# Values products of two heads at once, into two PSUM banks, in an attention and feed-forward layer on one core

## What was changed

The values products are made for two heads at once, at the end of each odd slot. The two heads' probabilities lie side by side in `pt_hi` (now twice as large) and `pt_lo`, and the context of the pair lies in banks 6 and 7, query tiles 0 and 1 of both heads in bank 6, 2 and 3 in bank 7. The context is evacuated in the even slot behind, in four pieces on ScalarE and four on VectorE. `vals` has one buffer in place of two and is fetched for a whole batch in its third slot. The key projection has no bank of its own any more: it is a turn, behind the third slot of a batch, and the two turn banks are 4 and 3. The output tiles come one slot later, and a few value turns and weight pieces move to other slots.

```diff
-            def pv(head, par):
-                k = head // HPG
-                pe.wait_ge(v_landed[k % 2], 16 * QT * (k // 2 + 1))
-                pe.wait_ge(ctx_split, START + head)
-                n = 0
-                for pt, done, halves in ((pt_hi[:, :], pt_hi_done, (0, 1)), (pt_lo[:, par, :], pt_split, (0,))):
+            def pv(pair):
+                pe.wait_ge(v_landed, 16 * QT * (2 * pair // HPG + 1))
+                pe.wait_ge(ctx_split, START + 2 * pair)
+                for part, (pt, done, halves) in enumerate(((pt_hi, pt_hi_done, (0, 1)), (pt_lo, pt_split, (0,)))):
+                    moving = pt[:, :, :].rearrange("p h (a c) -> p h a c", a=4)
                     for j in range(QT):
                         if j < 2:
-                            pe.wait_ge(done, START + head * 2 + j + 1)
-                        moving = in_quarters(pt, 32 * PAIRS[j], 32 * (PAIRS[j] + QT - j))
+                            pe.wait_ge(done, START + pair * 4 + 2 + j + 1)
                         for half in halves:
-                            last = mm(in_quarters(ps[:, CTX_BANK, :], 32 * j, P),
-                                      vals[:, k % 2, half, j * P:(j + 1) * P], moving, start=n == 0, stop=n == 3 * QT - 1)
-                            n += 1
-                last.then_inc(ctx_ready, 1)
+                            for bank in (0, 1)[j // 2:]:
+                                i = max(j, 2 * bank)
+                                width = 32 * (2 * bank + 2 - i)
+                                of = 32 * (PAIRS[j] + i - j)
+                                to = ps[:, CTX_BANK + bank, :].rearrange("p (h a c) -> p h a c", h=2, a=4)
+                                last = mm(to[:, :, :, 2 * 32 - width:], vals[:, half, j * P:(j + 1) * P],
+                                          moving[:, :, :, of:of + width], start=part + half + j == 0,
+                                          stop=part == 1 and j == 2 * bank + 1)
+                last.then_inc(ctx_ready, 2)
...
-            def ctx_low(head, b, h):
-                dve.wait_ge(ctx_hi, START + head + 1)
-                hi, lo = mid_of(b, h)
-                low(in_fours(lo), by_query(ps[:, CTX_BANK, :]), in_fours(hi)).then_inc(ctx_split, 1)
+            def ctx_low(pair, b, h):
+                for half in (0, 1):
+                    dve.wait_ge(ctx_hi, START + 4 * pair + 2 * half + 2)
+                    for par in (0, 1):
+                        hi, lo = mid_of(b, h + par)
+                        last = low(in_fours(lo, half), ctx_of(half, par), in_fours(hi, half))
+                        if half:
+                            last.then_inc(ctx_split, 1)
...
                     for p in late[head]:
                         free_bank(p)
+                    if n % 2 == 0 and head > 2:
+                        ctx_low(head // 2 - 2, done_b, done_h)
                     if g > G - 2:
                         gap_ffn(n)
                     reciprocal(head, par, 0)
                     reciprocal(head, par, 1)
                     divide(head, par, 0)
                     divide(head, par, 1)
                     if n < N - 1 or g < G - 1:
                         next_q(g, n)
...
-                    if h == 3:
-                        if b < B - 1:
-                            next_k(g, b)
...
-                    if n >= 2:
-                        ctx_low(head - 2, done_b, done_h)
...
+        for g, b in [(g, b) for g in range(G) for b in range(B)][1:]:
+            behind[(g * B + b) * HPG - 2].append(("k", g, b))
         for k in range(G * B - 1):
-            s = k * HPG + HPG + 2
+            s = k * HPG + HPG + 3
             amid[s].append(("out", k, 0))
-            amid[s + 1].append(("out", k, 1))
-            behind[s + 1].append(("out", k, 2))
-            (amid[s + 2] if k < G * B - 2 else behind[s + 1]).append(("out", k, 3))
+            if k < G * B - 2:
+                amid[s + 1].append(("out", k, 1))
+                behind[s + 1].append(("out", k, 2))
+                amid[s + 2].insert(0, ("out", k, 3))
...
@@ TensorE, the slot
                     for p in amid[g * N + n]:
                         take_turn(p)
-                    if n >= 2 or g > 0:
-                        pv(g * N + n - 2, n % 2)
-                    if h == 1:
-                        if b < B - 1:
-                            x_of(b + 1)
...
-                            k_project(b + 1)
...
                     for p in behind[g * N + n]:
                         take_turn(p)
+                    if n % 2 and 1 < g * N + n < G * N - 1:
+                        pv((g * N + n - 3) // 2)
```

More of the change, by code:

```diff
@@ L103, in layer @@
         kt = sb("kt", [P, 2, S], F32R)
-        with nc.sbuf_tensor("t_4", [P, 2, 2, S], F32) as t_4:
-            pass
-        vals = sb("vals", [P, 2, 2, S], F32R)
+        vals = sb("vals", [P, 2, S], F32R)
         stage = sb("stage", [P, 2, 2, S], F32R)
         probs = sb("probs", [P, PW])
-        pt_hi = sb("pt_hi", [P, PW], F32R)
+        with nc.sbuf_tensor("before_t_4", [P, PW], F32), nc.sbuf_tensor("t_4", [P, 2, S], F32) as t_4:
+            pass
+        pt_hi = sb("pt_hi", [P, 2, PW], F32R)
         with nc.sbuf_tensor("before_work", [P, PW], F32), nc.sbuf_tensor("work", [P, 5, S], F32) as work:
@@ L165, in layer @@
         behind = {s: [] for s in range(G * N)}
[L166 to L169, removed]
+        for b, t, s, at in ((0, 1, 0, behind), (0, 2, 0, behind), (0, 3, 0, behind), (1, 0, 1, amid), (1, 1, 1, behind),
+                            (1, 2, 2, amid), (1, 3, 3, amid), (2, 0, 4, amid), (2, 1, 4, behind), (2, 2, 5, behind),
+                            (2, 3, 8, behind), (3, 0, 9, amid), (3, 1, 9, behind), (3, 2, 12, behind),
+                            (3, 3, 13, amid)):
             at[s].append(("v", b, t))
+        for g, b in [(g, b) for g in range(G) for b in range(B)][1:]:
+            behind[(g * B + b) * HPG - 2].append(("k", g, b))
         for k in range(G * B - 1):
-            s = k * HPG + HPG + 2
+            s = k * HPG + HPG + 3
             amid[s].append(("out", k, 0))
-            amid[s + 1].append(("out", k, 1))
-            behind[s + 1].append(("out", k, 2))
-            (amid[s + 2] if k < G * B - 2 else behind[s + 1]).append(("out", k, 3))
-        for kt_, s, at in ((0, 12, behind), (1, 13, amid), (2, 13, behind), (3, 14, behind)):
+            if k < G * B - 2:
+                amid[s + 1].append(("out", k, 1))
+                behind[s + 1].append(("out", k, 2))
+                amid[s + 2].insert(0, ("out", k, 3))
+            else:
+                behind[s] += [("out", k, t) for t in (1, 2, 3)]
+        for kt_, s, at in ((0, 12, behind), (1, 13, amid), (2, 14, amid), (3, 14, behind)):
             at[(G - 1) * N + s].append(("x", 0, kt_))
@@ L281, in layer, with ctx_of, in_fours @@
         t3 = b_of(0, 3)
-        t4 = vals[:, 0, :, :], vals[:, 1, :, :], t_4[:, 1, :, :]
+        t4 = vals[:], pt_hi[:, 1, 0:2 * S].rearrange("p (k c) -> p k c", k=2), t_4
         quad_sil = [sil[:, 0, :], hid[0], sil[:, 1, :], hid[1]]
-        QUAD_UP, QUAD_GATE = (3, 0, 7, 4), (5, 2, 7, 4)
+        QUAD_UP, QUAD_GATE = (0, 1, 3, 4), (5, 2, 3, 4)
         def in_quarters(ap, lo, hi):
             return ap.rearrange("p (a c) -> p a c", a=4)[:, :, lo:hi]
[L292 to L297, removed]
+        def ctx_of(half, par):
+            return ps[:, CTX_BANK + half, par * 2 * P:(par + 1) * 2 * P].rearrange("p (a i r) -> p i a r", a=4, i=2)
+        def in_fours(ap, half):
+            return ap[:, half * 2 * P:(half + 1) * 2 * P].rearrange("p (i a r) -> p i a r", a=4, i=2)
         aside = nc.dram_tensor("aside", (2, P, PW), F32).ap()
@@ L309, in layer @@
         v_sent = [[sem(f"v_sent{b}{t}") for t in range(QT)] for b in range(B)]
-        v_landed = [sem(f"v_landed{p}") for p in range(2)]
+        v_landed = sem("v_landed")
         x_landed = [[sem(f"x_landed{b}{k}") for k in range(KT)] for b in range(B)]
@@ L432, in now_of @@
         def now_of(g):
-            return {5: (2, 3)} if g else {4: (0, 1), 5: (2, 3)}
+            return {6: (2, 3)} if g else {4: (0, 1), 5: (2, 3)}
         def end_of(g):
-            return {4: (0, 1)} if g else {}
-        then = {10: (0,), 12: (1,), 13: (2,), 14: (3,), 15: (4,)}
+            return {5: (0, 1)} if g else {}
+        then = {11: (0,), 12: (1,), 13: (2,), 14: (3,), 15: (4,)}
         def staged(piece):
@@ L523, in fetch_v, with send @@
                     sp.wait_ge(v_sent[b][t], 16)
[L524 to L529, removed]
+                sp.wait_ge(ctx_ready, START + k * HPG)
+                sp.dma_start(vals[:, :, t * P:(t + 1) * P].bitcast(F32),
+                             v_aside[b][:, :, t, g * P:(g + 1) * P]).then_inc(v_landed, 16)
+            def send(head, pairs, par):
                 sp.wait_ge(turn_landed[par], 16 * TURNS * (pairs + 1))
@@ L534, in turn, with read_back @@
```

(84 more changed lines are left out.)

76 lines of the change are left out of this document (24 added, 52 removed).

## What the kernel has to compute

```python
q = einsum('bsh,he->bse', x, w_q)              # 4 groups x 4 heads x 128
k, v = split(einsum('bsh,he->bse', x, w_kv))   # 4 groups x 128 each
scores = q . k * 128 ** -0.5, causal           # 64 heads (16 x batch 4), 512 x 512
probs  = softmax(scores)
ctx    = probs @ v
x = layernorm(x + ctx @ w_dense)
wu, wg, wd = (ternary_quant(w) for w in (W_up, W_gate, W_down))
x = layernorm(x + (silu(x @ wu.T) * (x @ wg.T)) @ wd.T)
```

## Baseline

| | |
|---|---|
| median of 3 runs | 1043.83 us |
| the profiled execution | 1042.3 us, its span 1040.4 us |
| TensorE busy | 1027.5 us (99%), 4966 matmuls |
| VectorE busy | 792.1 us (76%) |
| ScalarE busy | 510.2 us (49%) |
| GpSimd busy | 477.9 us (46%) |
| granted TensorE clock | 0.998 of full |
| attention slots, about | from 44 us to 690 us |

### One profiled run, no edit

The page is one execution under the profiler, slowest core; times in us unless marked ns, Lnnn a source line. Parts: engine busy times, 40 slices in busy tenths (PEclk is TensorE's granted clock), DMA queues, the critical chain, the costliest instruction groups (busy, mean ns, idle before and its releaser), DMA issues.

```text
span 1040.4 us, 15274 instructions
## 1 busy us (share of the span) xinstructions
PE 1027.5 (99%) x4966; PEld 870.4 (84%) x4966; DVE 792.1 (76%) x2153; ACT 510.2 (49%) x1170; POOL 477.9 (46%) x370
## 2 busy tenths in 40 slices
PE   8999999999999999999999999999999999999997
PEld 7878888888888888888888888888888878888885
DVE  6676767788888888888888999876466696478776
ACT  6465555556556556555545455552422441342443
POOL 5254224334343433433524645441379675667632
PEclk9999999999999999999999999999999999999999
DMA  7887776767665666666565455511021012011013
GB/s 263 252 293 231 210 222 204 213 199 222 205 192 169 189 187 192 200 195 182 161 195 162 145 172 156 164 44 41 1 82 41 1 40 72 11 40 42 11 41 121
DMA packets 95806, 149.89 MB, mean 144 GB/s; under 512 B 9200, under 2 KB 60400, under 8 KB 95728
## 3 DMA queue, kind: packets, MB, share of 16 engines
q1 hardware_dynamic: 88816, 136.35, 43.1%
q10 hardware_dynamic: 6912, 12.59, 4.0%
HBM read 94.37 MB, written 54.53 MB: 143 GB/s over the span
## 4 chain that ended last, share of the span: by engine, by line
PE 91%; DVE 3%; DMA 2%; POOL 2%; issue 1%; SPq 0%; ACT 0%; POOLq 0%; DVEq 0%; ACTq 0%
PE ps L1592 67%; PE ps L1626 11%; PE ps L1810 10%; PE ps L1729 1%; DMA v_aside<-stage 1%; PE ps L1648 1%; POOL raw L698 1%; POOL work L806 1%; DVE work L1450 1%; DMA probs<-in_w_v 1%; DMA fraw<-in_w_gate 0%; POOL work L800 0%; DVE mid_lo L1149 0%; PE ps L1731 0%; DVE raw L1474 0%
## 5 line engine op out<-in xcount | busy, mean ns | idle before, releaser
L674 POOL TENSOR_TENSOR pt_lo<-pt_lo,pt_hi 128x512 fp32r<-128x512 f32 (+1 forms) x128 | 200.1, 1586 | 274.7 <-ACT pt_hi L936 273.3
L1042 ACT ACTIVATE probs<-probs,negmax 128x128 f32<-128x128 f32 (+3 forms) x256 | 141.9, 557 | 175.5 <-DVE negmax L1325 175.5
L1592 PE MATMUL ps<-xt_hi,wa_lo 128*128 128x512 f32 x352 | 137.7, 391 | 0.0
L1298 DVE STREAM_TRANSPOSE turned<-probs 128x256 f32<-128x256 f32 (+1 forms) x384 | 133.7, 379 | 5.2 <-DMA aside<-turned 3.0
L1592 PE MATMUL ps<-xt_lo,wa_hi 128*128 128x512 f32 x352 | 137.6, 391 | 0.0
L1592 PE MATMUL ps<-xt_hi,wa_hi 128*128 128x512 f32 x352 | 137.3, 390 | 0.0
L1320 DVE CUSTOM_DVE_ANT_0 probs<-ps,mask 128x256 f32<-128x256 f32 (+2 forms) x192 | 103.3, 552 | 2.1 <-issue 0.5
L698 POOL TENSOR_SCALAR raw<-fraw,nthr 128x512 f32<-128x512 f32 x48 | 85.6, 1787 | 34.8 <-issue 14.2
L1592 PE MATMUL ps<-wd_hi,mid_hi 128*128 128x512 f32 x256 | 100.7, 393 | 0.0
L1592 PE MATMUL ps<-wd_hi,mid_lo 128*128 128x512 f32 x256 | 99.7, 389 | 0.0
L1592 PE MATMUL ps<-wd_lo,mid_hi 128*128 128x512 f32 x256 | 99.6, 389 | 0.0
(11 more groups left out here) (236 smaller groups left out, 2361.7 us busy)
## 6 DMA issues: line engine op xcount, KB each, us to landing
aside<-turned SPq DMA_DIRECT2D x64, 640.0 KB, 3.0
pt_lo<-aside SPq DMA_DIRECT2D x256, 160.0 KB, 3.2
v_aside<-stage SPq DMA_DIRECT2D x16, 512.0 KB, 5.0
vals<-v_aside SPq DMA_DIRECT2D x64, 128.0 KB, 3.8
resid<-in_x_t SPq DMA_DIRECT2D x16, 256.0 KB, 5.4
raw<-in_w_q SPq DMA_DIRECT2D x16, 256.0 KB, 4.1
fraw<-in_w_up ACTq DMA_DIRECT2D x16, 256.0 KB, 3.8
raw<-in_w_dense SPq DMA_DIRECT2D x16, 256.0 KB, 4.7
```

Source lines behind the costliest of these rows:

```text
L674: nc.gpsimd.tensor_tensor(to, to.bitcast(F32), in_quarters(pt_hi[:, :], lo, hi).bitcast(F32), ALU.subtract).then_inc(pt_split, 1)
L1042: nc.scalar.activation(t, t, ACT.Exp, bias=negmax[:, n % 2, i:i + 1], scale=SCALE, accum_out=rowsum[:, n % 2, i:i + 1]).then_inc(exp_done, 1)
L1298: last = nc.vector.transpose(to, probs[:, at:at + P * len(js)].rearrange("p (j kb k) -> p j kb k", kb=4, k=32))
L1592: last = mm(bank_ap, w, v, start=n == 0, stop=n == len(terms) - 1)
```

## Timing with the edit

The kernel now needs 0.55% more time.

The changed kernel takes 1048.91 us (median of 5 runs, 1045.88 to 1050.69) against 1042.59 us of the kernel before (5 runs, 1042.03 to 1044.36). The ratio is 1.0055 with a 95% interval of 1.0033 to 1.0078: slower by 6 us, where 3 us less were forecast (1039.5 us).

What follows compares the result with a forecast made beforehand. The prediction took TensorE to bound the attention slots: about 5 us saved by cheaper values products, less 1 us of waits in some third slots, gave 1039.5 us, range 1034 to 1050.

Steps and rivals of the forecast that it cites:

- TensorE is the bound, so time goes only if its work shrinks, and comes back where it waits: Attention slots: TensorE busy all of each 200 us stretch with hardly a wait, VectorE 82 to 84% busy.
- 18 matmuls in place of 24 save 0.16 us a pair, about 5 us: Values product of a head pair: same 7680 columns in fewer matmuls, 3.56 us for 3.72, about 5 us over 32 pairs.
- The risk is the query chain in the short third slot of a batch: Third slot, 7.3 us of TensorE work: query's low half ready at 7.5 or 8 us, waits of 1 us together.
- The strongest way to a slower kernel: Query chain takes 8.3 us or more in every batch's third slot: 15 us lost against 5 gained; slower had chance 0.25.

## Review

### Why the prediction was wrong

**The main cause.** The kernel is slower by 6 us because the probabilities of a pair come late to its product. Between one product and the next, two heads must be read back from DRAM, rounded by ScalarE and subtracted by GpSimd, and in the changed kernel this chain, not TensorE's own work, sets the time in many slots. With the bytes read back cut to a quarter the changed kernel fell from 1048.91 to 1041.84 us, with GpSimd's subtraction cut to a quarter to 1040.26, with both to 1033.12. The same cuts left the kernel before where it was (1042.15 and 1042.47 us against 1042.44). So this chain costs the changed kernel up to 15.8 us, and the wider products with what else moved are worth 9.3 us (1042.44 to 1033.12) where it doesn't bind: 15.8 less 9.3 is 6.5, about what was lost.

Which part of the change makes the chain bind is read from the trace and not shown by a run of its own. The buffers of both heads are held by one product, as the code has it, but SyncE's queue waited for a product before a read-back only 7 times, 10.7 us in all. In 20 of 31 pairs the read-backs came 1.7 us or more after the product's end, since the queue first sent a head's turned probabilities or a value tile, and waited for VectorE to write them. ScalarE passes the lateness on, as both roundings of a pair now stand ahead of the exponentials of the odd slot in its order: at 145.31 us the maxima of a slot were ready, and its exponentials began at 150.90, behind roundings that waited for landings. The chain that ended last runs from 138.05 to 203.70 us through read-backs, roundings, exponentials, divides and the next read-backs, without a matmul.

Against the kernel before, with the same work counted, 6.5 us are lost in group 0, where the value tiles are stored as well, 2.9 us won in slots 16 to 51, and 4.8 us lost from slot 52 to the end. With both cuts the last part still takes about 0.9 us more than before.

**TensorE is the bound, so time goes only if its work shrinks, and comes back where it waits.** This step holds. Its busy time fell by 3.5 us and its idle time rose by 11.9.

**18 matmuls in place of 24 save 0.16 us a pair, about 5 us.** Right in kind, too small in size. A pair's product takes 3.48 us where nothing waits, against 3.72 for two of the kernel before, 0.24 us less, 7.7 us for 32 pairs. With the products made head by head again in the new order the kernel took 1059.37 us, 10.5 us more.

**The risk is the query chain in the short third slot of a batch.** This is the step that failed: it looked at the wrong chain. That query chain went as forecast: TensorE waited for the low half of the query twice, 0.9 us in all, and such a third slot takes 7.28 us from scores to scores (419.23 to 426.51), just the 7.3 us reckoned for its own work. The sum had nothing at all for the way of the probabilities.

**The term that the sum lacked.** The prediction never followed a head's probabilities from `turned` to `pt_lo`. The diff shows a part of it: one wait ahead of the read-backs is now for the whole pair's product, two heads' read-backs and four value transfers stand in one run on one queue, and both heads' roundings stand ahead of one slot's exponentials. There is little room even in a slot where nothing waits: behind a product that ended at 419.23 us the first read-back was issued at 419.51, GpSimd subtracted from 430.04 to 436.26, and the next pair's low matmuls started at 436.09. There the landings were in time, and order made the chain long: ScalarE rounded from 427.43, right behind casts of weights, and GpSimd first made two low parts of weights (427.09 to 429.86). The earlier trace showed VectorE and ScalarE idle, and I took idle engines for slack in the chain that they are links of.

**The sum.** The forecast was 5 us gained and 1 us lost. Gained were 7.7 us (by the time of a pair) to 10.5 us (by the run with the products made head by head). Lost were 11.9 us of new idle time, and by estimate about 3 us through the clock: the mean granted clock is 0.995 for 0.998, over 1049 us, as it fell to 0.50 (1.2 GHz) behind long waits. The strongest way to a slower kernel that the prediction named was 1054 us by the query chain. It had the right direction for a wrong reason.

**What stays open.** No run changed the order on SyncE or ScalarE alone, so the held buffers, the order of the queue and the place of the roundings aren't told apart, and neither is the move of the key projection and the output tiles. How the 8.6 us of GpSimd's cut divide between the later low parts and VectorE, which that cut frees too (divides of 397 ns for 578), isn't told apart; the 7.1 us of the shorter read-back came with the divides still at 550 ns. The first form of the theory, that only the pairing leaves the chain without slack, fell: holding up each head's read-back by 1.13 us cost the kernel before 21 us and the changed one 8. More buffers for the probabilities weren't tried.

### What to carry to other kernels

When work for two items is joined, look at what the joined instruction holds and at what the queues now do in one run: buffers that used to come free one at a time come free together, and all refills are issued behind one another. Follow one item from free buffer to next use, through the order of every queue on its way, and lay its length beside the interval, in the slots with the most other traffic. An operation that waits for a transfer holds up everything behind it on its engine: here the exponentials of the next head. A list of waits names only the input that came last: with the value fetches left out the waits passed to the probabilities, and the time stayed at 1050.27 us.

### What the runs showed of the hardware

Some of VectorE's small operations end with an instruction of GpSimd. In the changed kernel a divide of 128 x 128 took 1.49 us behind four subtractions of GpSimd that ran from 147.14 to 153.41:

```profile
151.99 1.49 DVE L1304 TENSOR_SCALAR probs<-probs,rinv 128x128 f32<-128x128 f32 x1
```

In the kernel before, the row maxima's scaling (128 x 4 elements) took 1.14 us from 410.18. It ended at 411.32, as these two subtractions do (at 411.29):

```profile
408.18 3.11 POOL L674 TENSOR_TENSOR pt_lo<-pt_lo,pt_hi 128x512 fp32r<-128x512 f32 x2 [8.80 <-ACT pt_hi L936]
```

With GpSimd's subtraction cut to a quarter the divides went from 578 to 397 ns in the changed kernel, and the scaling from 613 to 219 ns in the kernel before. The Trainium skill ("SBUF — State Buffer", "SBUF: two separate sides") says that VectorE and GpSimd share a port pair, and that whichever starts first holds it as an exclusive lock for its whole instruction, where VectorE's operation runs in a mode with two ports or has two inputs in SBUF. These rows agree with a lock; which mode the divides ran in, no row shows. I had read the 1.14 us as the operation's own time. In the kernel before it cost nothing, since with the subtraction cut to a quarter that kernel took 1042.47 us.

The landing time of a transfer depends on what is issued beside it: the same 160 KB took 3.2 us at the median with four in a run, and 4.9 us with eight and the values behind them. With two small transfers ahead of each head's four it took 3.7 us in the changed kernel. With a quarter of its bytes it took 2.2 us, and the value transfers of unchanged size fell from 5.5 to 2.8 us with it.
